# Causal mask of a row maximum moved from a matmul into VectorE's instruction, and bias rows fed as one full-height bf16 matmul per bank

## Chip, core and metric

One core of a Trainium2 chip runs one program. The metric is the device time of one execution in microseconds (us); a lower time is better. Times of before are the median of three runs. The engines are called PE (TensorE, matmuls; PEld is its weight load), DVE (VectorE), ACT (ScalarE), POOL (GpSimd) and SP (SyncE, which here issues the DMAs).

## What is computed

Eight graphs of 1024 nodes with 128 features pass through two layers. The biases of four products and the causal softmax are what the change touches:

```python
h = jnp.concatenate([X, agg], axis=-1)
out = jax.nn.relu(jnp.einsum('bnf,fo->bno', h, W) + b)           # L0 gnn, bias L0_gnn_b
...
logits = xf @ router_w.T + router_b                              # L0 ffn, routes each row to 1 of 32 experts
...
sx = jnp.einsum('bsh,ndh->bnsd', x, hl_w) + hl_b[None, :, None, :]   # L1 ffn, 4 heads of 32
q = jnp.einsum('bnsd,neod->bneso', sx, wq)                       # 4 experts a head
k, v = ...
causal = jnp.where(jnp.tril(jnp.ones((s, s), bool)), 0.0, -jnp.inf)
scores = jnp.einsum('bnesd,bntd->bnest', q, k) * d ** 0.5 + causal
att = jax.nn.softmax(scores, axis=-1)
...
hx = jnp.where(pm, 0.0, hx @ fc2_w.T + fc2_b)                    # last feed-forward
```

## The kernel before

The program has a setup block (constants, weights, a table of cosines), a block that normalises all rows into a DRAM table, ten bodies, and a final stage. A body is one pipeline over up to four graphs at once: `maps` is the graph in the attention maps of the second layer, `first` the next graph, in the first layer, `search` the one after it, whose neighbours are looked up, and `mixing` the one before, whose experts are mixed. Seven bodies run a `maps` and a `first` graph side by side; one has `first` without `maps`, one `maps` without `first`.

All engines walk the same list of slots (`SLOTS_ALL`), each with its own part of the work, and meet at semaphores alone. The slots of `maps` are fixed by `maps_jobs`: 12 projections (x3T, sxT, k, q, v, sxN), then 24 slots in which only the row maxima of the first pair of heads are made, then 8 pairs of 24 steps, each with a block of transposed scores (`scores`, L1005), its exponential on ACT (L1113), the weighted sums (`weighted`, L1021) and the row maxima of the next pair. The units of `first` and `search` are laid over the slots by `lay`. PE, DVE and ACT take their instructions in the order of the slots.

A row maximum ("max" job) is one tile of 128 queries by up to 512 keys. PE makes the scores in one of three PSUM banks (`ring_m`, L962). Where the tile holds the diagonal (`own`; widths 128, 256, 384 and 512), a second matmul with identb as its moving operand adds a mask of -1e30 above the diagonal to the last 128 columns (L965). DVE takes the maximum of each row (L1394) and so frees the bank. There are 12 such tiles a head, 8 of them `own`, so 16 masked maxima a pair. The mask that the exponentials need (`mask_exp`, L1007) is another matmul, which stays.

The q and k tiles of a pair are stacked in three parts by 12 DMAs each on SP's queue (`stack`, L739); the first maximum of a body waits for both stacks (L954 to L957).

Four products add a bias row by a matmul with one contraction row, `ones[1, 128]` by the bias row in fp32, for every tile of 128 nodes: gnn (L873 to L875, 8 tiles a graph), the router's logits (L882, L883, 8 tiles of 32 columns), sxN (L947, L948, 8 tiles) and fc2 in the final stage (L1702, L1703, 8 tiles). Each fp32 matmul is two instructions in the trace.

The final stage runs twice, with four graphs each, as 26 steps a graph (`POST`) in a fixed order over PE, ACT, DVE and POOL.

Of the kernel before, what the change touches and what calls it, by code (L numbers as in the profile page):

```python
# [7 lines left out]
BF16 = mybir.dt.bfloat16  # L8
# [261 lines left out]
def build(nc, a, out):  # L270


    with ExitStack() as ctx:
# [24 lines left out]
        mask_max = sb("mask_max", [P, P], BF16)  # L298
# [3 lines left out]
        b_gnn = sb("b_gnn", [1, C])  # L302
        w_route = sb("w_route", [P, E_MOE])
        b_route = sb("b_route", [1, E_MOE])
# [10 lines left out]
        b_hl_row = sb("b_hl_row", [1, P])  # L315
# [12 lines left out]
        b_fc2 = sb("b_fc2", [1, P])  # L328
# [70 lines left out]
        gT = wb("gT", [P, N])  # L399
# [6 lines left out]
        sxf = sxn[:, :, :, :].rearrange("p t n d -> p (t n d)")  # L406

# [13 lines left out]
        consts = sem("consts")  # L421
        act_step = sem("act_step")
# [113 lines left out]
        t_rel, times = (scratch[:, 2 + i, 0:NREL * TENC] for i in range(2))  # L536
        with nc.Block() as block:
            @block.sync
            def _(sp):
                for dst, src in (  # L540
                    (w_gnn[:, :, :], a["L0_gnn_W"].rearrange("(k p) o -> p k o", p=P)),
                    (b_gnn[:, :], a["L0_gnn_b"]), (w_route[:, :], a["L0_ffn_router_w"]), (b_route[:, :], a["L0_ffn_router_b"]),
# [6 lines left out]
                    (b_hl_row[:, :], a["L1_ffn_hl_b"]),  # L549
# [9 lines left out]
                for n in range(NH):  # L559
                    r = slice(D * n, D * (n + 1))  # L560
                    for dst, src in (
# [3 lines left out]
                        (b_fc1[r, :], a["L1_ffn_fc1_b"].rearrange("o p -> p o")), (b_fc2[:, r], a["L1_ffn_fc2_b"]),  # L565
# [5 lines left out]

            @block.gpsimd
            def _(pool):
                for t in (wq[:, :, :], wk[:, :], wv[:, :], w_fc1[:, :], w_fc2[:, :]):
                    nc.gpsimd.memset(t, 0.0)
                nc.gpsimd.memset(w_gate[:, :, :], 0.0).then_inc(consts, 1)
# [13 lines left out]
                for m in (ident, identb):  # L590
# [4 lines left out]
                                        base=0, pattern=[[-1, P]], channel_multiplier=1)  # L595
# [7 lines left out]
            def _(dve):  # L603
# [12 lines left out]
                dve.wait_ge(w_in, 16 * len(loads))  # L616

# [73 lines left out]
        def half_tiles(c):  # L691
            return range(HT * c, HT * (c + 1))
# [28 lines left out]
        def body(maps, first, search, mixing):  # L721
            with nc.Block() as block:
# [114 lines left out]
                def _(pe):  # L837
# [19 lines left out]
                    def first_unit(name):  # L857
# [9 lines left out]
                        elif kind == "gnn":  # L867
# [3 lines left out]
                            first_taken(pe, ("aggT", 1))  # L871
                            for k, t in enumerate(half_tiles(c)):
                                nc.tensor.matmul(dst[:, cols(k)], xT[:, cols(t)], w_gnn[:, 0, :], start=True, stop=False)  # L873
                                nc.tensor.matmul(dst[:, cols(k)], aT[:, cols(t)], w_gnn[:, 1, :], start=False, stop=False)
                                last = nc.tensor.matmul(dst[:, cols(k)], ones[:, :], b_gnn[:, :], start=False, stop=True)  # L875
                            last.then_inc(f_ready, 1)
                        elif kind == "logit":
                            dst = open_first(name)
                            first_taken(pe, ("x1T", 1))
# [964 lines left out]
```

## Time and profile before

| | |
|---|---|
| Median of three runs | 4237.54 us (4226.62 to 4238.07) |
| The profiled execution | 4207.35 us, its span 4205.7 us |
| Mean granted PE clock | 0.854 of full speed |
| Busy share of the span: PE, PEld, DVE, ACT, POOL | 75%, 46%, 59%, 35%, 24% |
| Mask matmuls of the maxima (L965) | 1024, 257.5 us busy |
| Row maxima on DVE (L1394) | 1536, 809.3 us busy |
| One-row bias matmuls (L875, L948, L1703, L883) | 128 instructions each; 41.7, 43.5, 46.8, 39.3 us busy |

How to read it: busy time is from the first to the last cycle of each instruction, and matmuls overlap, so the distance from one start to the next tells more of a matmul's price than its own length. The granted clock has two levels, 0.50 and 1.00 (1.2 and 2.4 GHz); a window that holds both shows a value between. "Idle before" is an engine's idle time ahead of an instruction and what ended it; "issue" means that nothing in the profile shows what it waited for.

### The profile page before, as it was taken

Reading aid. Unit: us, or ns where it says so; the run is one execution under the profiler, and the core shown is the slowest. Engines: PE = TensorE matmul, PEld = TensorE weight load, DVE = VectorE, ACT = ScalarE, POOL = GpSimd, SP = SyncE. Lnnn points to the kernel's source line nnn. Section 1 sums busy time; section 2 is a strip of 40 time slices with the busy share of each in tenths; the row PEclk is TensorE's granted clock in tenths of the full one; section 3 lists DMA queues with packets and bytes.
Section 4 is the critical chain, followed back from the end, with each engine's and each line's share of the span. In section 5 each row is a group of like instructions: output and inputs, shape, how many; then the busy total and the mean of one; then the engine's idle time right before and its main releaser. Section 6 shows DMA issues by size and latency. Waiting matters only on the chain. (4 is left out here: it accounts for less than half of the span.)

```text
span 4205.7 us, 49047 instructions
## 1 busy us (share of the span) xinstructions
PE 3165.1 (75%) x15968; PEld 1925.0 (46%) x15968; DVE 2482.0 (59%) x6293; ACT 1471.1 (35%) x2843; POOL 998.1 (24%) x861
## 2 busy tenths in 40 slices
PE   0016488987898788878887888878887899897537
PEld 0013354555455545544454555544555455554325
DVE  5445654766477557755675657664764264553686
ACT  0001313551355234532454235413551355254111
POOL 0525321123211232113222312131221000101454
PEclk9997759996999789987998799969996999798555
DMA  3435342313231323223321414141412020210120
GB/s 106 60 51 74 57 84 38 96 21 85 42 72 40 81 48 69 46 66 59 63 53 35 89 45 72 16 92 34 99 20 56 16 66 11 61 31 4 47 60 20
DMA packets 176514, 229.63 MB, mean 55 GB/s; under 512 B 41060, under 2 KB 132750, under 8 KB 176206
## 3 DMA queue, kind: packets, MB, share of 16 engines
q1 hardware_dynamic: 153038, 178.48, 15.4%
q0 software_dynamic: 23168, 47.49, 10.7%
q8 instruction: 139, 2.28, 0.2%
q14 instruction: 169, 1.38, 0.1%
HBM read 137.75 MB, written 25.17 MB: 39 GB/s over the span
## 5 line engine op out<-in xcount | busy, mean ns | idle before, releaser
L1394 DVE TENSOR_REDUCE mrow<-ring_m 128x1 f32<-128x512 f32 (+3 forms) x1536 | 809.3, 551 | 841.1 <-PE ring_m L965 545.5
L1113 ACT ACTIVATE probs<-pc 128x512 f32<-128x512 f32 (+3 forms) x1536 | 737.4, 493 | 1237.5 <-PE acc L1021 632.6
L802 POOL DMA_INDIRECT feats<-table,idx x724 | 713.1, 985 | 1899.2 <-DVE agg L1339 1242.1
L1005 PE MATMUL pc<-qs,ks 128*128 128x512 f32 (+3 forms) x1536 | 694.1, 460 | 101.0 <-ACT qs L1090 79.7
L962 PE MATMUL ring_m<-ks,qs 96*128 96x512 f32 (+3 forms) x1536 | 633.1, 440 | 71.7 <-DVE mrow L1394 55.6
L1021 PE MATMUL acc<-probs,values 128*64 128x512 f32 (+3 forms) x3072 | 616.5, 525 | 0.0
L1005 PEld LDWEIGHTS pc<-qs,ks 128*128 128x128 f32 x1536 | 301.8, 197 | 326.3 <-ACT probs L1113 154.6
L962 PEld LDWEIGHTS ring_m<-ks,qs 96*128 96x128 f32 x1536 | 333.2, 219 | 127.7 <-DVE mrow L1394 95.5
L831 POOL TENSOR_TENSOR outs<-outs,pad 128x1024 f32<-128x1024 f32 x32 | 68.2, 2131 | 1003.9 <-DVE outs L1425 1003.8
L854 PE MATMUL ring_f<-ident,xn 128*128 128x128 f32 x192 | 39.9, 358 | 347.3 <-DMA xn<-table 300.5
L1021 PEld LDWEIGHTS acc<-probs,values 128*64 128x64 f32 x3072 | 195.4, 142 | 230.6 <-issue 190.2
L965 PE MATMUL ring_m<-mask_max,identb 128*128 128x128 bf16 x1024 | 257.5, 251 | 0.0
L1007 PE MATMUL pc<-mask_exp,identb 128*128 128x128 bf16 x1024 | 239.2, 236 | 0.0
L1090 ACT ACTIVATE qs<-ring_m 32x512 fp32r<-32x512 f32 x256 | 138.5, 583 | 269.3 <-PE ring_m L973 267.6
L1130 ACT ACTIVATE adj<-adj,minus_half 128x1024 f32<-128x1024 int32 x64 | 73.4, 1147 | 408.3 <-DVE pri L1280 408.3
L896 PE MATMUL ring_f<-xT,w 128*128 128x512 f32 x256 | 154.1, 686 | 81.0 <-ACT scratch L1066 77.7
L854 PEld LDWEIGHTS ring_f<-ident,xn 128*128 128x128 f32 x192 | 30.1, 186 | 365.1 <-DMA xn<-table 308.2
L1339 DVE TENSOR_REDUCE agg<-feats 128x128 f32<-128x1024 f32 (+1 forms) x64 | 145.4, 2271 | 66.9 <-DMA feats<-table,idx 61.6
L965 PEld LDWEIGHTS ring_m<-mask_max,identb 128*128 128x128 bf16 x1024 | 109.7, 107 | 133.3 <-issue 88.1
L1007 PEld LDWEIGHTS pc<-mask_exp,identb 128*128 128x128 bf16 x1024 | 101.5, 99 | 128.1 <-issue 91.6
L1286 DVE MAX8 top<-pri 128x8 f32<-128x1024 f16 x128 | 156.2, 1220 | 0.9
L915 PE MATMUL ring_f<-xT,aT 128*128 128x512 f32 x256 | 149.9, 676 | 2.0 <-DVE aT L1226 1.6
(242 smaller groups left out, 4774.7 us busy)
## 6 DMA issues: line engine op xcount, KB each, us to landing
adj<-in_adj SPq DMA_DIRECT2D x128, 512.0 KB, 4.6
qs<-parts_h SPq DMA_DIRECT2D x192, 128.0 KB
qs<-probs SPq DMA_DIRECT2D x96, 128.0 KB
qs<-parts_l SPq DMA_DIRECT2D x96, 128.0 KB
feats<-table,idx POOLq DMA_INDIRECT x724, 4.3
x_d<-x SPq DMA_DIRECT2D x16, 512.0 KB, 4.7
ks<-parts_h SPq DMA_DIRECT2D x64, 128.0 KB, 2.4
scratch<-in_x SPq DMA_DIRECT2D x8, 512.0 KB, 5.9
```

What stands on the lines that cost most here:

```text
L802: nc.gpsimd.indirect_dma_start(feats[h][:, slot - h * HALF[0], :], None, table[:, :], bass.IndirectOffsetOnAxis(ap=idx[:, t, slot:slot + 1 ...
L896: nc.tensor.matmul(dst[:, :], w1[:, cols(c)], xT[:, bank(half)], start=True, stop=False)
L915: nc.tensor.matmul(dst[:, :], aT[:, cols(i)], xT[:, bank(c)], start=True, stop=True).then_inc(f_ready, 1)
L962: last = nc.tensor.matmul(dst[:, 0:w], qs[e % 2][0:96, n, cols(i)], ks[0:96, n, c * HALF_N:c * HALF_N + w], start=True, stop=not own)
L965: last = nc.tensor.matmul(dst[:, w - P:w], identb[:, :], mask_max[:, :], start=False, stop=True)
L1005: last = nc.tensor.matmul(pc[k % 2][:, 0:w], ks[:, n, cols(j)], qs[p // 2 % 2][:, n, s0:s0 + w], start=True, stop=not own)
L1007: last = nc.tensor.matmul(pc[k % 2][:, 0:P], identb[:, :], mask_exp[:, :], start=False, stop=True)
L1021: nc.tensor.matmul(acc[64 * g:64 * g + 64, s0 - c * HALF_N:s0 - c * HALF_N + w], v, probs[k % PROBS][:, 0:w], start=(j == 0), stop=(j == H ...
L1113: nc.scalar.activation(probs[k % PROBS][:, 0:w], pc[k % 2][:, 0:w], ACT.Exp, scale=SCALE).then_inc(pr_ready, 1)
L1286: did_s(nc.vector.max(top[:, t, 8 * r:8 * r + 8], pri[r % 2][:, :]))
L1339: nc.vector.tensor_reduce(dst, feats[h][:, 0:slots, :].rearrange("p s c -> p c s"), AX.X, ALU.max).then_inc(feats_free, 1)
L1394: nc.vector.tensor_reduce(mrow[:, g, i, c:c + 1], src[:, 0:w], AX.X, ALU.max).then_inc(m_vec, 1)
```

## The change

Three things are changed.

The masked maxima lose their second matmul. `mask_max` becomes 512 columns wide, zero but for the last 128, and DVE adds it and takes the row maximum in one instruction, `tensor_tensor_reduce`, that writes the masked scores back into the PSUM bank and the maximum into `mrow`. Tiles without the diagonal keep `tensor_reduce`. Each masked maximum has one matmul less; nothing else moves.

The biases become tiles of 128 rows in bf16, zero but for three rows, which hold three parts of the fp32 bias (its bf16 rounding, the rounding of the rest, and the rest of that), repeated over the columns of a bank. One matmul with `ones_b` (128 by 128 ones in bf16) opens each bank with the bias, and the products accumulate on it. A graph has 7 such matmuls in place of 32 one-row ones.

The setup splits the biases on DVE in five steps and copies the parts into place with 60 DMAs on SP's queue, and SP waits for them at the end of the block. `gT` shares the memory of `sxn`, so ACT waits for the store of `sxn` before it first writes `gT`.

```diff
-        b_gnn = sb("b_gnn", [1, C])
+        b_gnn = sb("b_gnn", [P, HALF_N], BF16)
...
-        mask_max = sb("mask_max", [P, P], BF16)
+        mask_max = sb("mask_max", [P, HALF_N], BF16)
+        ones_b = sb("ones_b", [P, P], BF16)
...
+                sp.wait_ge(bias_split, 1)
+                spreads = [(b_gnn, "gnn"), (b_route, "route"), (b_hl_row, "hl"), (b_fc2, "fc2")]
+                for tile, which in spreads:
+                    at = bias_at[which]
+                    n = at.stop - at.start
+                    reps = tile.shape[1] // n
+                    for row, part in enumerate(bias_parts):
+                        for rep in range(reps):
+                            sp.dma_start(tile[row:row + 1, rep * n:(rep + 1) * n], part[:, at]).then_inc(stored, 16)
+                copies = sum(3 * tile.shape[1] // (bias_at[which].stop - bias_at[which].start) for tile, which in spreads)
+                sp.wait_ge(stored, 16 * copies)
...
+                for t in (b_gnn, b_route, b_hl_row, b_fc2):
+                    nc.gpsimd.memset(t[:, :], 0.0)
+                nc.gpsimd.memset(ones_b[:, :], 1.0)
...
+                step(nc.vector.tensor_copy(bias_parts[0], bias_row))
+                step(nc.vector.tensor_tensor(bias_row, bias_row, bias_parts[0], ALU.subtract))
+                step(nc.vector.tensor_copy(bias_parts[1], bias_row))
+                step(nc.vector.tensor_tensor(bias_row, bias_row, bias_parts[1], ALU.subtract))
+                nc.vector.tensor_copy(bias_parts[2], bias_row).then_inc(bias_split, 1)
...
+                            nc.tensor.matmul(dst[:, :], ones_b[:, :], b_gnn[:, :], start=True, stop=False)
                             for k, t in enumerate(half_tiles(c)):
-                                nc.tensor.matmul(dst[:, cols(k)], xT[:, cols(t)], w_gnn[:, 0, :], start=True, stop=False)
-                                nc.tensor.matmul(dst[:, cols(k)], aT[:, cols(t)], w_gnn[:, 1, :], start=False, stop=False)
-                                last = nc.tensor.matmul(dst[:, cols(k)], ones[:, :], b_gnn[:, :], start=False, stop=True)
+                                nc.tensor.matmul(dst[:, cols(k)], xT[:, cols(t)], w_gnn[:, 0, :], start=False, stop=False)
+                                last = nc.tensor.matmul(dst[:, cols(k)], aT[:, cols(t)], w_gnn[:, 1, :], start=False, stop=k == HT - 1)
...
-                            last = nc.tensor.matmul(dst[:, 0:w], qs[e % 2][0:96, n, cols(i)], ks[0:96, n, c * HALF_N:c * HALF_N + w],
-                                                    start=True, stop=not own)
-                            if own:
-                                last = nc.tensor.matmul(dst[:, w - P:w], identb[:, :], mask_max[:, :], start=False, stop=True)
-                            last.then_inc(m_ready, 1)
+                            nc.tensor.matmul(dst[:, 0:w], qs[e % 2][0:96, n, cols(i)], ks[0:96, n, c * HALF_N:c * HALF_N + w],
+                                             start=True, stop=True).then_inc(m_ready, 1)
...
                         elif kind == "gT":
+                            if name[1] == 0 and name[2] == 0:
+                                act.wait_ge(stored, 16)
...
-                            w = (i % HT + 1) * P if c == i // HT else HALF_N
-                            nc.vector.tensor_reduce(mrow[:, g, i, c:c + 1], src[:, 0:w], AX.X, ALU.max).then_inc(m_vec, 1)
+                            if c == i // HT:
+
+                                w = (i % HT + 1) * P
+                                nc.vector.tensor_tensor_reduce(out=src[:, 0:w], in0=src[:, 0:w], in1=mask_max[:, HALF_N - w:], scale=1.0,
+                                                               scalar=-3.4e38, op0=ALU.add, op1=ALU.max,
+                                                               accum_out=mrow[:, g, i, c:c + 1]).then_inc(m_vec, 1)
+                            else:
+                                nc.vector.tensor_reduce(mrow[:, g, i, c:c + 1], src[:, :], AX.X, ALU.max).then_inc(m_vec, 1)
```

The logits, sxN and fc2 are changed as gnn is.

Where the order of instructions is concerned, the change shows at two places. The first is PE at the end of the projections of a body: the last tiles of sxN (w_hl by osb, with the bias from b_hl_row), followed by the first maxima (ks by qs, with mask_max). Before:

```order
L947 MATMUL ring_m<-w_hl,osb 128x128
L948 MATMUL ring_m<-b_hl_row,ones 128x128
L962 MATMUL ring_m<-ks,qs 128x128
L965 MATMUL ring_m<-mask_max,identb 128x128
L962 MATMUL ring_m<-ks,qs 128x256
L965 MATMUL ring_m<-mask_max,identb 128x128
L962 MATMUL ring_m<-ks,qs 128x384
```

And with the change:

```order
L978 MATMUL ring_m<-b_hl_row,ones_b 128x512
L980 MATMUL ring_m<-w_hl,osb 128x128 x4
L994 MATMUL ring_m<-ks,qs 128x128
L994 MATMUL ring_m<-ks,qs 128x256
L994 MATMUL ring_m<-ks,qs 128x384
L994 MATMUL ring_m<-ks,qs 128x512 x2
```

The bias goes from behind each tile to ahead of the bank, once for four tiles, and the maxima follow each other with no mask between them.

The second place is SP's queue in the setup, behind the last weight (w_gate); scratch holds the split biases, and the rows that issue no transfer belong to the end of the block and to the barrier. Before:

```order
L568 DMA b_fc<-in_L_ffn_fc_b 1x32
L568 DMA w_gate<-in_L_ffn_gate_w 32x4x4
L537 UNCONDITIONAL_BRANCH
L482 ISA
L646 UNCONDITIONAL_BRANCH
L649 DMA table<-scratch 8x128
```

And with the change:

```order
L579 DMA scratch<-in_L_ffn_fc_b 1x32
L579 DMA w_gate<-in_L_ffn_gate_w 32x4x4
L591 DMA b_gnn<-scratch 1x16x8 x12
L591 DMA b_route<-scratch 1x16x2 x24
L591 DMA b_hl_row<-scratch 1x16x8 x12
L591 DMA b_fc<-scratch 1x16x8 x12
L547 UNCONDITIONAL_BRANCH
```

Sixty copies now stand between the last weight and the end of the block.

## Rows read from the trace of the kernel before

**Rows 1.** Windows: start:end, length, busy (count) of PE, PEld, DVE, ACT, POOL, PEclk, DMA, GB/s
```profile
1429.40:1449.00 19.60, 19.56 (x82) 15.65 (x82) 5.81 (x11) 1.32 (x4) 0.00 (x0) 0.67 0.71 169
1449.00:1454.20 5.20, 5.20 (x17) 3.51 (x16) 3.94 (x12) 0.00 (x0) 0.00 (x0) 0.51 0.00 0
1454.20:1469.90 15.70, 10.28 (x34) 6.61 (x33) 15.26 (x53) 2.44 (x4) 7.92 (x8) 0.50 0.32 97
1469.90:1478.90 9.00, 9.00 (x33) 7.97 (x33) 1.74 (x4) 0.00 (x0) 6.85 (x8) 0.50 0.26 51
...
1490.70:1840.00 349.30, 301.55 (x1684) 175.16 (x1684) 220.28 (x553) 163.97 (x324) 72.79 (x69) 0.96 0.23 48
4099.00:4141.50 42.50, 42.36 (x120) 28.13 (x120) 16.62 (x25) 6.39 (x6) 13.43 (x5) 0.54 0.00 0
```

**Rows 2.** Timeline of PE, projections: start, length, engine, line, tiles, count
```profile
1431.29 0.80 PE L873 MATMUL ring_f<-w_gnn,xT 128*128 128x128 f32 x2
...
1433.16 0.80 PE L873 MATMUL ring_f<-w_gnn,xT 128*128 128x128 f32 x2
...
1436.91 3.78 PE L942 MATMUL ring_m<-wv,sT 128*128 128x128 f32 x16
...
1449.85 0.80 PE L947 MATMUL ring_m<-w_hl,osb 128*128 128x128 f32 x2
...
1451.29 0.80 PE L947 MATMUL ring_m<-w_hl,osb 128*128 128x128 f32 x2
...
1454.19 0.47 PE L962 MATMUL ring_m<-ks,qs 96*128 96x128 f32 x1
```

**Rows 3.** Timeline of SP's queue in the same body: start, length of issue
```profile
1435.57 8.20 SPq L739 DMA_DIRECT2D qs<-probs  x12
```

**Rows 4.** The page, DMA issues: count, size of each, median us to landing
```profile
ks<-parts_h SPq DMA_DIRECT2D x64, 128.0 KB, 2.4
```

**Rows 5.** Timeline of PE in the last body, its first maximum
```profile
3624.30 0.45 PE L962 MATMUL ring_m<-ks,qs 96*128 96x128 f32 x1 [5.94 <-issue]
```

**Rows 6.** Timeline of DVE, the first step on sxN of the body above
```profile
1448.82 0.69 DVE L1387 TENSOR_SCALAR pad<-ring_m 128x512 bf16<-128x512 f32 x1 [11.11 <-PE ring_m L948]
```

**Rows 7.** Timeline of PE in the long stage, clock at 1.00
```profile
1521.52 0.40 PE L962 MATMUL ring_m<-ks,qs 96*128 96x512 f32 x1
...
1521.80 0.48 PE L1005 MATMUL pc<-qs,ks 128*128 128x512 f32 x1
1522.12 0.40 PE L962 MATMUL ring_m<-ks,qs 96*128 96x512 f32 x1
1522.45 1.94 PE L1021 MATMUL acc<-probs,values 128*64 128x512 f32 x8
...
1531.89 0.48 PE L962 MATMUL ring_m<-ks,qs 96*128 96x512 f32 x1
1532.21 0.40 PE L1005 MATMUL pc<-qs,ks 128*128 128x512 f32 x1
...
1532.49 0.42 PE L962 MATMUL ring_m<-ks,qs 96*128 96x384 f32 x1
...
1532.92 1.94 PE L1021 MATMUL acc<-probs,values 128*64 128x512 f32 x8
```

**Rows 8.** Groups by line and form on DVE: count, busy us, mean ns, idle before
```profile
L1394 DVE TENSOR_REDUCE mrow<-ring_m 128x1 f32<-128x512 f32 x768 | 517.8, 685 | 411.4 <-PE ring_m L962 257.0 <-PE ring_m L965 139.9 <-issue 11.4
...
L1237 DVE CUSTOM_DVE_ANT_0 scratch<-ring_f,edge 128x512 f32<-128x512 f32 x128 | 85.8, 684 | 12.3 <-PE ring_f L915 12.3
...
L1394 DVE TENSOR_REDUCE mrow<-ring_m 128x1 f32<-128x128 f32 x256 | 73.1, 286 | 288.7 <-PE ring_m L965 276.9 <-PE ring_m L962 11.4
```

**Rows 9.** Timeline of DVE in the setup: after the weights, and the next block
```profile
26.96 1.11 DVE L620 TENSOR_SCALAR scratch<-time_w 128x64 f32<-128x64 f32 x5 [15.83 <-DMA w_gate<-in_L_ffn_gate_w]
...
34.66 0.17 DVE L644 MEMSET scratch<- 8x128 f32 x1 [1.30 <-PEq L483]
```

**Rows 10.** Timeline of SP's queue in the setup, a one-row load
```profile
2.08 0.29 SPq L556 DMA_DIRECT2D b_route<-in_L_ffn_router_b  x1
```

More of the change, by code:

```diff
@@ L406, in build @@
         sxf = sxn[:, :, :, :].rearrange("p t n d -> p (t n d)")
+        gT = sxf
         ring_m = [work.enter_context(nc.psum_tensor(f"ring_m{i}", [P, HALF_N], F32)) for i in range(MAPS_BUFS)]
@@ L421, in build @@
         consts = sem("consts")
+        bias_split = sem("bias_split")
         act_step = sem("act_step")
@@ L536, in build @@
         t_rel, times = (scratch[:, 2 + i, 0:NREL * TENC] for i in range(2))
+        bias_at, bias_w = {}, 0
+        for bias_name, bias_n in (("gnn", C), ("route", E_MOE), ("hl", P), ("fc2", P)):
+            bias_at[bias_name] = slice(bias_w, bias_w + bias_n)
+            bias_w += bias_n
+        bias_row = scratch[0:1, 1, 0:bias_w]
+        bias_parts = [scratch[0:1, 1, 512 + 256 * i:512 + 256 * i + bias_w // 2].bitcast(BF16) for i in range(2)]
+        bias_parts.append(scratch[0:1, 2, 512:512 + bias_w // 2].bitcast(BF16))
         with nc.Block() as block:
@@ L879, in first_unit @@
                             first_taken(pe, ("x1T", 1))
+                            nc.tensor.matmul(dst[:, 0:T * E_MOE], ones_b[:, :], b_route[:, :], start=True, stop=False)
                             for t in range(T):
                                 o = dst[:, t * E_MOE:(t + 1) * E_MOE]
[L882 to L883 removed]
+                                last = nc.tensor.matmul(o, xT[:, cols(t)], w_route[:, :], start=False, stop=t == T - 1)
                             last.then_inc(f_ready, 1)
@@ L945, in maps_job @@
                             dst = open_maps(name)
+                            nc.tensor.matmul(dst[:, :], ones_b[:, :], b_hl_row[:, :], start=True, stop=False)
                             for k, t in enumerate(half_tiles(name[1])):
-                                nc.tensor.matmul(dst[:, cols(k)], x3T[:, cols(t)], w_hl[:, :], start=True, stop=False)
-                                last = nc.tensor.matmul(dst[:, cols(k)], ones[:, :], b_hl_row[:, :], start=False, stop=True)
+                                last = nc.tensor.matmul(dst[:, cols(k)], x3T[:, cols(t)], w_hl[:, :], start=False, stop=k == HT - 1)
                             last.then_inc(m_ready, 1)
@@ L1701, in _ @@
                                 ts = slice(t * P, (t + 1) * P)
-                                nc.tensor.matmul(dst[:, ts], h1[i][:, ts], w_fc2[:, :], start=True, stop=False)
-                                last = nc.tensor.matmul(dst[:, ts], ones[:, :], b_fc2[:, :], start=False, stop=True)
+                                if t % HT == 0:
+                                    nc.tensor.matmul(dst[:, t * P:(t + HT) * P], ones_b[:, :], b_fc2[:, :], start=True, stop=False)
+                                last = nc.tensor.matmul(dst[:, ts], h1[i][:, ts], w_fc2[:, :], start=False, stop=t % HT == HT - 1)
                         else:
```

18 lines of the change are left out of this document (8 added, 10 removed).

## The prediction

> **What bounds the kernel now.** I read the page first, then a table of windows over one graph, then the timelines of the stages that the change touches. Over the whole span TensorE (PE) is the busiest engine, but that share is a mean over stages with different bounds, so the table of windows [rows 1] takes one graph apart. From 1429.4 to 1454.2 us PE is busy in 24.76 of 24.80 us, while VectorE (DVE) has work for 9.75: the projections of one graph's attention (v, sxN) and the gnn products of the next graph run through PE alone. From 1454.2 to 1469.9 DVE is the full one (15.26 of 15.70). From 1469.9 to 1478.9 PE is full again (9.00 of 9.00) and DVE all but idle: that is the router's logits. From 1490.7 on PE is busy in 301.55 of 349.30 us (86%) and DVE in 63%. In one stretch of the final stage, which runs once for each of two groups of four graphs, PE is busy in 42.36 of 42.50 us.
>
> The clock column says more. In the projections, in the window of DVE, in the logits and in the final stage it reads 0.50 to 0.67, in the long stage 0.96. At 1449.0 it has fallen to the lower of its two levels (1.2 GHz, against 2.4) while PE was busy without a gap; the work there is pairs of a 128-row product and a one-row bias product.
>
> **What a one-row bias costs.** In the timeline at the low level [rows 2] a gnn tile (two products and a bias) repeats every 1433.16 - 1431.29 = 1.87 us, an sxN tile (a product and a bias) every 1451.29 - 1449.85 = 1.44 us. The sixteen instructions of v, eight products with no bias between them, take 3.78 us, so 0.24 each and 0.47 a product. A product and a bias in turn take 1.44, not 2 x 0.47, so the alternation costs another 0.5 a tile. Without it a bank of gnn is 8 x 0.47 = 3.8 us plus one bf16 pass of 512 columns, 512 / 1.2 GHz = 0.43 us, so 4.2 instead of 4 x 1.87 = 7.5. A bank of sxN is 4 x 0.47 + 0.43 = 2.3 instead of 5.8. The logits are 8 x 0.47 + 0.21 = 4.0 instead of 9.0. I price all of it at the low level.
>
> **Projections of the seven bodies that have both stages.** From 1429.4 on PE would need 4.2 + 3.8 + 4.2 + 2.3 + 2.3 = 16.8 us and reach the first maximum (L962) at 1446.2 instead of 1454.19. What is late next is SyncE's copy of the stacked q: twelve transfers issued from 1435.57 for 8.20 us [rows 3], each landing 2.4 us later if they are like those of k [rows 4], so at 1446.2 as well. In the last body, with no gnn beside it, PE already stands still 5.94 us ahead of that first maximum [rows 5]; nothing is won there. DVE follows: it waits 11.11 us for sxN's bias before its stretch begins [rows 6], so the full stretch moves forward whole. Gain 1454.2 - 1446.2 = 8 us, times 7: **56 us**.
>
> **Logits.** 9.0 - 4.0 = 5.0 us in each of 8 graphs, and DVE has nothing to do meanwhile: **40 us**. The first body has gnn without sxN: 2 x 3.3 = 6.6, taken as **6 us**.
>
> **Final stage (fc2).** The 42.50 us hold three graphs' fc2, eight tiles of 1.44 us each, 11.5 us. With two bf16 passes each is 8 x 0.47 + 2 x 0.43 = 4.6, so 21 us could go from PE. Of the 21.5 that would remain DVE needs 16.62 and POOL 13.43 in a chain of their own, so I take two thirds, 14 us a group: **28 us**, with 10 and 42 as ends.
>
> **The mask in the maximum.** There are 16 masked maxima in each pair of heads, 8 pairs, 8 graphs: 1024. The 16 of the first pair lie in the window that DVE bounds; there PE's saving is worth nothing. The other 112 a graph lie in the long stage, 896 in all. The matmul's record overstates it, as the timeline at the high level shows [rows 7]. A 512-column maximum with its mask reaches the next score product after 1521.80 - 1521.52 = 0.28 us; one without a mask after 1532.21 - 1531.89 = 0.32. There the mask hides a weight load, and taking it out costs 0.04. Ahead of the weighted sum (L1021) it is 0.43 us with the mask, for only 384 columns, and 0.33 without: 0.10 to win. These are the ends; I take the middle, 0.03 us, times 896, times PE's share of 0.86: **23 us** (-31 to 77).
>
> On DVE the row maximum becomes an add and maximum in one instruction that writes its sum back to PSUM. The kernel has that instruction already, with its sum to SBUF: 684 ns for 512 columns, against 685 for the plain row maximum [rows 8]. So I take 0. A saving is excluded, since the same columns are read. For a PSUM output there is no row; the upper end is that the 512 columns take twice as long (a rival below).
>
> **Setup.** This is paid. The block of constants ends when DVE has finished; DVE starts when the last weight lands, at 26.96, and the next block's first instruction is at 34.66 [rows 9], 1.3 us after it ends at 33.4. Now DVE first splits the row of 416 values in five steps. A step of 64 columns takes 1.11 / 5 = 0.22 us there; 352 columns more at 1.04 ns (below) make it 0.59, so 2.9 us. SyncE then issues 60 small copies, which nothing covers after 33.4. The issue of a one-row load took 0.29 us [rows 10], one of the stacked q 8.20 / 12 = 0.68. I take 0.40, nearer the small one: 26.96 + 2.9 + 24 + 2.4 for the landing = 56.3, **23 us later** (16 to 40). The larger fills on POOL lie before the last weight lands and cost nothing; without that cover they would be some 2 us. The semaphore that ScalarE now waits for ahead of gT belongs to the store of sxn, which is issued right behind sxN, more than 48 slots ahead; if it were late, ScalarE's exponentials would queue behind it. The tile shared by gT and sxf moves no work.
>
> **Sum.** 56 + 40 + 6 + 28 + 23 - 23 = 130 us. The profiled execution took 4207.35 us and would take 4077; it is 0.7% below the median of the three runs, 4237.54. The same 130 off the median gives **4107 us**.
>
> **The clock, weighed against a rule.** The Trainium skill (TensorE: Matmul & The Clock Gate, Part 1) says that the throttled state is the default, that activity releases the throttle and an idle stretch puts it back. The trace differs at 1449: low with 5.20 of 5.20 us busy. By the rule alone the new bias passes, which replace work with no idle time in it, would leave the clock as it is and the sum at 130 us; by the trace they may raise it (the first rival, 181 us). The sum is priced at the low level.
>
> **Rivals.**
> - *The clock stays up* once the one-row products are gone. For it: it fell among them. Against: PE now waits for the stacked q and then for DVE. Price: the logits at the high level save another 2 us in 8 graphs, the first 6 us of the long stage run at twice the speed (3 us in 7), the final stage 7 us a group: 51 more, 4056 us. Chance 0.13.
> - *The projections give nothing back*, because DVE, full from 1454 to 1470, had its end set by something else (its own search steps). Against: it waits 11.11 us for PE just before. 4107 + 56 = 4163 us. Chance 0.15.
> - *A thinner stream lowers the clock in the long stage.* Without masks PE has more gaps. The clock of 0.96 means the low level for 8% of the time; if that doubled, 0.08 of 7 x 349 us would run at half speed, with 0.86 of it PE's: 0.08 x 2443 x 0.5 x 0.86 = 84 us, 4191 us. Chance 0.06. The rule of the Trainium skill (TensorE: Matmul & The Clock Gate, Part 1) on idle stretches speaks for this one.
> - *Slower: DVE's write back into the bank that it reads.* If reading and writing one bank cannot overlap, the column part, (685 - 286 ns over 384 columns [rows 8]) 1.04 ns each, is paid twice: 0.33 us for the mean of 320 columns. In the window that DVE bounds all 16 count, 5.3 us in 8 graphs, 43; in the long stage 896 x 0.33 = 296, half of it on the path: 148. 4107 + 191 = 4298 us. It turns the gain into a loss from 130 / (128 + 448) = 0.23 us a masked maximum on. For it: no row shows a PSUM output. Against: an instruction of two inputs is as fast as one of one. Chance 0.08.
>
> **How the numbers follow.** The forecast has 0.58. Its own range is 4065 to 4150 (42 down, of the 54 + 14 us that the better ends of mask and final stage would add; 43 up, with the setup at 40 and half of the mask's worse end). The range 4045 to 4175 adds the first two rivals and leaves out the last two, 0.14. Under 0.3%, 13 us, a measurement of this kernel can't tell a difference from none. The first four cases are faster, 0.92; I take 0.02 off for several terms at their bad ends at once, so faster has 0.90, within 0.3% has 0.03, and slower 0.07, most of the last rival.
>
> **What would show it.** Right: no matmul with the maximum's mask; the masked maximum on DVE within 50 ns of the plain one; logits of about 4 us; the first maximum some 2.4 us behind the last issue of the stacked q, with PE waiting for it; the second block of the program about 23 us later. Wrong: PE still reaches the first maximum last; the masked maximum near 1 us at 512 columns; a lower clock in the long stage; a setup longer by 40 us.

## The result, and the profile after

The changed kernel took 4122.44 us (median of 4 runs, 4094.43 to 4128.54) against 4232.08 us (4 runs of before beside it): 0.9733 of the time, 95% interval 0.968 to 0.9786. That is 109.6 us less; the forecast was 4107, range 4045 to 4175. The profiled execution took 4094.43 us, its span 4092.8, against a span of 4205.7 before: 113 us less, where the sum gave 130.

Windows of one graph and of the final stage, as [rows 1] (start:end, length, busy (count) of PE, PEld, DVE, ACT, POOL, PEclk, DMA, GB/s):

```profile
1432.00:1442.40 10.40, 10.40 (x68) 10.20 (x68) 7.03 (x14) 1.32 (x4) 0.00 (x0) 0.75 0.89 217
1442.40:1449.10 6.70, 0.19 (x2) 0.00 (x0) 4.44 (x13) 0.00 (x0) 0.00 (x0) 0.87 0.91 213
1449.10:1464.90 15.80, 10.13 (x28) 6.35 (x28) 14.93 (x61) 2.44 (x4) 8.41 (x9) 0.50 0.29 86
...
1480.00:1829.30 349.30, 300.66 (x1572) 172.87 (x1571) 223.19 (x664) 163.07 (x324) 77.16 (x73) 0.93 0.25 49
3985.00:4028.00 43.00, 23.60 (x94) 14.84 (x94) 36.77 (x62) 11.07 (x11) 23.41 (x9) 0.78 0.00 0
```

PE has done gnn, v and sxN in 10.4 us at a mean clock of 0.75, and then stands still for 6.7 us. The first 349.3 us of the long stage keep PE busy for 300.66 us, hardly less than the 301.55 of before, though 112 mask matmuls are gone from it; the clock reads 0.93 instead of 0.96. In the final stage DVE is now the fullest engine (36.77 of 43.00), and the clock of this stretch reads 0.78, where it read 0.54 before.

Timeline of PE at the end of the projections, as [rows 2], and SP's queue, as [rows 3]:

```profile
1438.21 0.38 PE L904 MATMUL ring_f<-b_gnn,ones_b 128*128 128x512 bf16 x1
...
1441.32 0.38 PE L978 MATMUL ring_m<-b_hl_row,ones_b 128*128 128x512 bf16 x1
1441.54 1.05 PE L980 MATMUL ring_m<-w_hl,osb 128*128 128x128 f32 x8
1449.14 2.80 PE L994 MATMUL ring_m<-ks,qs 96*128 96x128 f32 x6 [6.55 <-issue]
...
1464.14 3.46 PE L915 MATMUL ring_f<-w_route,xT 128*128 128x32 f32 x16
```
```profile
1438.73 8.48 SPq L771 DMA_DIRECT2D qs<-probs  x12
```

The last copy of the stacked q is issued by 1447.2, and the first maximum starts 1.9 us later, at 1449.14, with PE idle before it. The profile shows no landing for these copies; those of k take 2.4 us [rows 4]. The logits' products take 3.46 us, 3.63 with their bias; products and biases together took 9.0 before.

DVE, by line and form (count, busy us, mean ns, idle before), as [rows 8], and a piece of its timeline:

```profile
L1431 DVE TENSOR_REDUCE mrow<-ring_m 128x1 f32<-128x512 f32 x512 | 350.8, 685 | 252.1 <-PE ring_m L994 238.5 <-issue 11.4
L1427 DVE CUSTOM_DVE_ANT_0 ring_m<-ring_m,mask_max 128x512 f32<-128x512 f32 x256 | 177.8, 695 | 141.0 <-PE ring_m L994 140.3
...
L1427 DVE DVE_READ_ACCUMULATOR2_ANT mrow<- 128x1 f32 x1024 | 143.7, 140 | 0.0
```
```profile
1451.55 0.69 DVE L1427 CUSTOM_DVE_ANT_0 ring_m<-ring_m,mask_max 128x512 f32<-128x512 f32 x1
1452.16 0.14 DVE L1427 DVE_READ_ACCUMULATOR2_ANT mrow<- 128x1 f32 x1
1452.16 0.16 DVE L1193 TENSOR_SCALAR nv<-nv 128x8 f32<-128x8 f32 x1
...
1452.65 0.68 DVE L1431 TENSOR_REDUCE mrow<-ring_m 128x1 f32<-128x512 f32 x1
1453.25 0.15 DVE L1198 TENSOR_TENSOR ra<-ra,nv 128x8 f32<-128x8 f32 x1
```

The masked maximum takes 695 ns, the plain one 685. A second instruction reads out the accumulator for 140 ns, but the next one starts with it, at 1452.16: from start to next start the masked maximum takes 0.61 us, the plain one 0.60.

SP's queue and DVE in the setup, as [rows 9] and [rows 10]:

```profile
29.36 7.55 SPq L591 DMA_DIRECT2D b_gnn<-scratch  x12
36.95 15.44 SPq L591 DMA_DIRECT2D b_route<-scratch  x24
52.44 7.54 SPq L591 DMA_DIRECT2D b_hl_row<-scratch  x12
60.02 7.54 SPq L591 DMA_DIRECT2D b_fc<-scratch  x12
```
```profile
69.86 0.17 DVE L676 MEMSET scratch<- 8x128 f32 x1 [34.27 <-PEq L485]
```

The 60 copies are issued from 29.36 to 67.56, 0.63 us each, and the second block starts 35.2 us later than at 34.66.

Where the 113 us come from, stage by stage in the two traces (stages are cut at PE's first gnn product or its bias, its first maximum, and its first and last score product of a graph):

| stage | forecast | measured |
|---|---|---|
| start of the first gnn (296.2 to 330.7): the setup | -23 | -34.6 |
| first body, from gnn to the next gnn | 6 + 5 | 7.9 (gnn 6.9, logits 5.4, the rest -4.4) |
| gnn to the first maximum, 7 bodies | 56 | 58.1 |
| first maximum to first scores, 8 bodies (7 logits) | 35 | 43.0 |
| long stages, first to last score, 8 bodies | 23 | 2.7 |
| after the last score: final stage | 28 | 36.6 |
| the short pieces between | 0 | -0.7 |
| sum | 130 | 113.0 |

Two rows are off by more than ten: the long stages, which gave back next to nothing for their masks, and the setup.

### The profile page after: what moved, and what is told of

It reads as the page before. It is cut to its first block and busy times, and to the rows that moved or that the text cites. A ratio compares the mean times of both kernels' runs of the same rounds, so it can differ in the third digit from the quotient of the medians.

```text
span 4092.8 us, 47190 instructions
## 1 busy us (share of the span) xinstructions
PE 2907.0 (71%) x14488; PEld 1735.8 (42%) x14488; DVE 2516.1 (61%) x7322; ACT 1468.1 (36%) x2843; POOL 1004.0 (25%) x866
## 3 DMA queue, kind: packets, MB, share of 16 engines
q1 hardware_dynamic: 154958, 178.49, 15.9%
## 5 line engine op out<-in xcount | busy, mean ns | idle before, releaser
L1427 DVE CUSTOM_DVE_ANT_0 ring_m<-ring_m,mask_max 128x128 f32<-128x128 f32 (+3 forms) x1024 | 498.6, 498 | 558.2 <-PE ring_m L994 542.9
L1034 PE MATMUL pc<-qs,ks 128*128 128x512 f32 (+3 forms) x1536 | 685.8, 454 | 109.1 <-ACT qs L1121 80.9
L1050 PE MATMUL acc<-probs,values 128*64 128x512 f32 (+3 forms) x3072 | 631.1, 535 | 0.0
L1431 DVE TENSOR_REDUCE mrow<-ring_m 128x1 f32<-128x512 f32 x512 | 350.8, 685 | 252.1 <-PE ring_m L994 238.5
L928 PE MATMUL ring_f<-xT,w 128*128 128x512 f32 x256 | 165.1, 731 | 85.4 <-ACT scratch L1095 82.3
L958 PE MATMUL ring_f<-xn,scratch 128*128 128x128 f32 x1024 | 139.0, 293 | 9.6 <-ACT scratch L1100 8.5
```

Of the source, the lines that this page charges most:

```text
L928: nc.tensor.matmul(dst[:, :], w1[:, cols(c)], xT[:, bank(half)], start=True, stop=False)
L1034: last = nc.tensor.matmul(pc[k % 2][:, 0:w], ks[:, n, cols(j)], qs[p // 2 % 2][:, n, s0:s0 + w], start=True, stop=not own)
L1050: nc.tensor.matmul(acc[64 * g:64 * g + 64, s0 - c * HALF_N:s0 - c * HALF_N + w], v, probs[k % PROBS][:, 0:w], start=(j == 0), stop=(j == H ...
L1427: nc.vector.tensor_tensor_reduce(out=src[:, 0:w], in0=src[:, 0:w], in1=mask_max[:, HALF_N - w:], scale=1.0, scalar=-3.4e38, op0=ALU.add, o ...
L1431: nc.vector.tensor_reduce(mrow[:, g, i, c:c + 1], src[:, :], AX.X, ALU.max).then_inc(m_vec, 1)
```

## The experiments

The table has every run; the ratio is to the runs of before that were timed beside it on the same chip (their median was 4230 us for e1 to e8 and 4221.97 for e9 and e10). "Low" is the time in the long stages of the first seven bodies at the lower level of PE's clock (1.2 GHz), from the profiled execution. A window's clock tells it too: 2 x (1 - PEclk) x length.

| kernel | median us | ratio, 95% interval | low, us |
|---|---|---|---|
| before | 4232.08 | 1 | 215.6 |
| changed | 4122.44 | 0.9733 (0.968 to 0.9786) | 338.6 |
| e1_bias_only | 4121.15 | 0.9742 (0.971 to 0.9773) | 264.6 |
| e2_plain_max | 4115.36 | 0.973 (0.9696 to 0.9764) | 375.2 |
| e3_zero_mask | 4124.71 | 0.9752 (0.9721 to 0.9783) | 271.6 |
| e4_early_bias | 4089.45 | 0.9659 (0.9625 to 0.9693) | 353.3 |
| e5_mask_only | 4224.67 | 0.9985 (0.9962 to 1.0009) | 305.2 |
| e6_stack_act | 4074.88 | 0.9637 (0.9608 to 0.9666) | 321.4 |
| e7_fc2_rows | 4111.59 | 0.9728 (0.9702 to 0.9754) | 335.6 |
| e8_stack_act_pe_mask | 4073.65 | 0.9638 (0.9613 to 0.9662) | 261.1 |
| e9_heads_first | 4051.57 | 0.9583 (0.9538 to 0.9628) | 361.0 |
| e10_heads_pe_mask | 4046.11 | 0.9575 (0.9529 to 0.9622) | 235.7 |

### Where the mask's gain went: e1, e2, e3

e1 gives the mask back to PE and the plain maximum to DVE, on top of the new biases:

```diff
-                            nc.tensor.matmul(dst[:, 0:w], ..., start=True, stop=True).then_inc(m_ready, 1)
+                            last = nc.tensor.matmul(dst[:, 0:w], ..., start=True, stop=not own)
+                            if own:
+                                last = nc.tensor.matmul(dst[:, w - P:w], identb[:, :], mask_max[:, :], start=False, stop=True)
+                            last.then_inc(m_ready, 1)
```

> The changed kernel with the mask of the maxima back on PE and the plain row maximum on DVE; only the bias part of the change is left. In the changed kernel the first 64 pair stretches of the long stages together took 2.7 us less than before, with 126 us more at the lower clock (215.6 to 338.6 us in the seven bodies with a first graph or a search). Theory 1: each pair is 0.77 us faster without its 16 mask matmuls (a fit over the 64 stretches, 49 us), and the clock, which falls more often because PE now stands idle in their place, takes 46 us back. By it this kernel takes the same time as the changed one within 12 us (4110 to 4134), with about 215 us at the lower clock in the long stages of the first seven bodies. Theory 2: the bias part itself makes the clock fall more often in the long stage; then it stays near 339 us and this kernel is 30 to 50 us slower than the changed one. Theory 3: the extra 0.14 us on DVE after each masked maximum (1024 reads of the accumulator, 143.7 us) lies on the path; then this kernel is faster than the changed one by 20 us or more in the long stages.

e2 takes the mask from both engines. It leaves out the mask of the maxima, so its output is not the reference's; only its time is of use:

```diff
-                            if c == i // HT:
...
-                                nc.vector.tensor_tensor_reduce(out=src[:, 0:w], in0=src[:, 0:w], in1=mask_max[:, HALF_N - w:], ...
+                            w = (i % HT + 1) * P if c == i // HT else HALF_N
+                            nc.vector.tensor_reduce(mrow[:, g, i, c:c + 1], src[:, 0:w], AX.X, ALU.max).then_inc(m_vec, 1)
...
-                                nc.scalar.activation(..., ACT.Exp, scale=SCALE).then_inc(pr_ready, 1)
+                                nc.scalar.activation(..., ACT.Exp, scale=0.01).then_inc(pr_ready, 1)
```

> The changed kernel with no mask in the maxima at all: PE as in the changed kernel, DVE with the plain row maximum, so without the 1024 reads of the accumulator. It leaves out the mask of the maxima, and its exponentials use a scale of 0.01, so that the sums stay finite; no instruction else differs. Theory 1 (PE thinner, clock lower): the same time as the changed kernel within 12 us, with some 340 us at the lower clock in the long stages of the first seven bodies. Theory 3 (DVE's extra 0.14 us lies on the path): 30 to 60 us faster than the changed kernel.

e3 keeps DVE's masked maximum and puts a matmul that adds zeros where the mask's was on PE:

```diff
-                            nc.tensor.matmul(dst[:, 0:w], ..., start=True, stop=True).then_inc(m_ready, 1)
+                            last = nc.tensor.matmul(dst[:, 0:w], ..., start=True, stop=not own)
+                            if own:
+                                last = nc.tensor.matmul(dst[:, w - P:w], identb[:, :], mask_max[:, 0:P], start=False, stop=True)
+                            last.then_inc(m_ready, 1)
```

> The changed kernel with the second matmul of each masked maximum put back on PE, adding zeros (the first 128 columns of the widened mask), while DVE still adds the mask: PE has its old stream, DVE its new one. Theory 1: PE pays the 49 us again and gets the clock back: some 215 us at the lower clock in the long stages of the first seven bodies, and the time of the changed kernel within 12 us. Theory 3: the time of the kernel with the bias part alone plus 20 us or more, since DVE has its extra 0.14 us again, whatever the clock. If the clock stays near 339 us here, a thinner PE stream is not what lowers it.

All three take the time of the changed kernel: 4121.15, 4115.36 and 4124.71 us. So the new biases alone bring the whole gain, and neither engine's part of the mask has a price that shows in the total. Theory 3 falls: without the accumulator reads (e2) nothing is won.

The low clock tells why. Long stage of the second body (to which the largest share of the extra low time falls), windows of before, of the changed kernel, e1 and e3, in this order:

```profile
1050.80:1391.90 341.10, 300.78 (x1663) 173.23 (x1663) 214.14 (x532) 161.67 (x319) 70.77 (x68) 0.96 0.25 49
```
```profile
1041.40:1394.90 353.50, 311.04 (x1550) 173.74 (x1551) 217.39 (x644) 161.30 (x319) 74.48 (x73) 0.89 0.26 48
```
```profile
1052.70:1395.00 342.30, 300.97 (x1663) 175.05 (x1663) 214.09 (x533) 161.56 (x319) 74.89 (x72) 0.96 0.27 50
```
```profile
1057.40:1402.10 344.70, 303.37 (x1662) 174.77 (x1662) 216.83 (x644) 161.43 (x319) 74.87 (x72) 0.95 0.27 49
```

With 113 matmuls fewer PE is busy longer, at a clock of 0.89. With the zero matmuls of e3 the clock is back at 0.95, whatever DVE does. (It is not back in full: theory 1 had some 215 us of low clock for e1 and e3, and they have 264.6 and 271.6.) Over all twelve profiles the two kinds do not overlap: the five with a second matmul on PE (before, e1, e3, e8, e10) have 215.6 to 271.6 us of low clock, mean 249.7, the seven without 305.2 to 375.2, mean 341.5. Their seven long stages take the same time: 2398.4 and 2398.9 us in the mean. A least-squares fit over the twelve gives 0.34 us of length for each us of low clock, and 31 us for the second matmuls at an equal clock; 31 over 784 of them is 0.04 us each. 92 us more of low clock cost 0.34 x 92 = 31 us.

The traces also show both sides in shorter stretches. The score products cut a long stage into stretches, from the first one of a pair of heads to the first one of the next pair; seven of them hold 16 masked maxima each. The sixth of the seventh body ran at the upper level from end to end in all twelve profiles. Windows of before, of the changed kernel and e3:

```profile
3477.42:3513.30 35.88, 32.17 (x204) 19.96 (x205) 20.04 (x50) 20.14 (x39) 0.00 (x0) 1.00 0.05 15
```
```profile
3406.20:3441.21 35.01, 31.13 (x188) 19.44 (x189) 20.80 (x66) 20.12 (x39) 0.00 (x0) 1.00 0.05 16
```
```profile
3433.18:3469.10 35.92, 32.14 (x204) 19.95 (x205) 20.84 (x66) 20.12 (x39) 0.00 (x0) 1.00 0.05 16
```

The five kernels with the second matmul take 35.85 to 35.92 us here, the seven without it 34.95 to 35.01: 0.9 us less for 16 masks, 0.056 each, with DVE's mask (35.01) or without any (34.95, e2). Seventeen stretches ran at the upper level in kernels of both kinds; fourteen of them show 0.8 to 1.1 us, three nothing or the reverse. A fit over all 588 stretches of the seven bodies, with a length of its own for each of the 49, gives 0.70 us for 16 masks, 34 us in all, and 0.38 us for each us of low clock, 35 us for the 92. The gain is there, and the clock takes it back.

Timeline of PE in the changed kernel, where it falls to the lower level in the long stage:

```profile
1553.39 1.13 PE L928 MATMUL ring_f<-xT,w 128*128 128x512 f32 x2 [1.03 <-ACT scratch L1095]
...
1558.38 1.12 PE L928 MATMUL ring_f<-xT,w 128*128 128x512 f32 x2 [1.41 <-ACT scratch L1095]
...
1561.62 2.08 PE L928 MATMUL ring_f<-xT,w 128*128 128x512 f32 x2 [0.94 <-ACT scratch L1095]
1563.63 0.60 PE L929 MATMUL ring_f<-adj,spread 32*128 32x512 bf16 x1
```

Here the experts of the next graph go back and forth between PE and ACT, and PE waits 0.9 to 1.4 us for each. The pair of matmuls that takes 1.12 us at 1558.38 takes 2.08 at 1561.62, so the clock has fallen to the lower level between them. PE waited at the same slots of before too, 0.94 to 1.27 us, and there the clock stays at 1.00. The Trainium skill (TensorE: Matmul & The Clock Gate, A second HAM failure mode: psum-queue depth-cycling) tells of a kernel whose clock swings to and fro because the engine is idle for a moment between groups of matmuls. The trace agrees in part: the clock falls among such waits here, while before, with waits of up to 1.27 us, it does not. That fewer matmuls lower the clock is shown by e3; why nearly the same waits bring it down in one stream and not in the other stays open.

### The mask alone: e5

The mask part on top of the kernel before:

```diff
-                                last = nc.tensor.matmul(dst[:, w - P:w], identb[:, :], mask_max[:, :], start=False, stop=True)
...
+                                nc.vector.tensor_tensor_reduce(out=src[:, 0:w], in0=src[:, 0:w], in1=mask_max[:, HALF_N - w:], ...
```

> The kernel before with the mask part of the change alone (the mask in DVE's instruction, gT in the memory of sxn); the biases stay one-row matmuls. Theory 1: in the long stages the time that the mask matmuls give back goes to the clock, which is low for 290 to 390 us there instead of 215.6; those stages keep their length within 12 us. Ahead of them, in the window that DVE fills, sixteen accumulator reads of 0.14 us a graph come on top, 18 us over eight graphs, if that window is still DVE's. So 4218 to 4255 us, no faster than before. The prediction's step (a mask is worth 0.03 us in the long stage, nothing elsewhere): 23 us faster, about 4207.

4224.67 us, a ratio of 0.9985: no gain that can be told, and the 23 us of the forecast (0.9946) lie outside the interval. The low clock rose from 215.6 to 305.2 us. The 18 us that theory 1 added for the window behind the first maximum are not there: it takes 36.5 us as before, since a masked maximum has the pitch (start to next start) of a plain one.

### The setup: e4

```diff
+                for dst, src in [(bias_row[:, bias_at["gnn"]], a["L0_gnn_b"]), ...
+                    sp.dma_start(dst, src).then_inc(bias_in, 16)
...
+                dve.wait_ge(bias_in, 16 * (3 + NH))
...
             def _(act):
+                act.wait_ge(consts, 1)
+                act.wait_ge(bias_split, 1)
+                for tile, which in ((b_gnn, "gnn"), (b_route, "route"), (b_hl_row, "hl"), (b_fc2, "fc2")):
...
+                        act.dma_start(tile[row:row + 1, :].rearrange("o (r n) -> o r n", n=n),
+                                      part[:, at].rearrange("o (r n) -> o r n", r=1).broadcast_to([1, reps, n])).then_inc(stored, 16)
```

> The changed kernel with another setup: the bias rows are loaded first, DVE splits them while the weights are still on their way, and ACT's queue copies the parts into place with 12 transfers whose source repeats the row, in place of 60 on SP's queue behind the last weight. If the 35 us by which the second block starts later (34.66 to 69.86) are the issue of the 60 copies and nothing later gives them back, the second block starts at 33 to 37 us, and the time is 30 to 36 us below the changed kernel (about 4088). If the first body or the table absorbs a later start, less than 15 us.

Timelines of ACT's queue and of DVE in the setup:

```profile
13.65 2.40 ACTq L668 DMA_DIRECT2D b_gnn<-scratch  x3
16.08 1.96 ACTq L668 DMA_DIRECT2D b_route<-scratch  x3
...
37.52 0.17 DVE L679 MEMSET scratch<- 8x128 f32 x1 [1.30 <-PEq L486]
```

The second block starts at 37.52, just past the 37 that was expected (DVE waits 1.5 us longer for the last weight than before, and ACT's table load now stands behind its copies), and the time is 4089.45 us, 33 us below the changed kernel's median. The copies cost their issue, and nothing later gave it back.

### The final stage: e7

fc2's bias as one-row matmuls again, on top of e4:

```diff
-                                if t % HT == 0:
-                                    nc.tensor.matmul(dst[:, t * P:(t + HT) * P], ones_b[:, :], b_fc2[:, :], start=True, stop=False)
...
+                                last = nc.tensor.matmul(dst[:, ts], ones[:, :], b_fc2_row[:, :], start=False, stop=True)
```

> The early bias rows with fc2's bias as one-row matmuls again (64 in the final stage, twice): everything ahead of the final stage stays. If the 36.6 us by which the final stage became shorter all come from fc2, this takes 4125 us (36 us over the 4089.45 of the early bias rows). By the prediction's term, 28 us over. If the final stage became shorter for another reason (a higher clock, the mask), less than 15 us over.

From the last score on, this kernel takes 342.8 us, e4 306.4 and before 343.1: the 36 us are fc2's. The spans differ by 30.9 us (4108.9 and 4078.0), since e7's long stages happen to be 8 us shorter, and the medians by 22. It is the stage in the traces that tells the first answer of the expectation from the second; the medians alone would not.

### What holds the first maximum: e6, e8, e9, e10

e6 takes the first stacked q from SP's queue to ACT's, on top of e4; e8 is the same with the mask on PE:

```diff
+                        if maps is not None and slot and ("q", 0, 1) in maps_jobs(slot - 1):
+                            maps_taken(act, ("q", 0, 1))
...
+                                    act.dma_start(qs[0][D * g:D * (g + 1), n, :].bitcast(F32), ...).then_inc(stacked[1], 16)
```

> The changed kernel with the early bias rows and the twelve transfers of a body's first stacked q on ACT's queue, ahead of v, in place of SP's queue behind those of k. If their landing is what holds the first maximum (PE stands still for 6.55 us ahead of it), the first maximum comes 5 to 7 us earlier in each of 8 bodies, and the time is 40 to 56 us below that of the early bias rows alone (4089.45): 4033 to 4050. If the idle time there is also what lowers the clock, the low stretch of 37.5 us that begins with it goes too, the stretch from the first maximum to the first scores is shorter by some 5 us, and the time is 4000 to 4020. If DVE or the stack of k holds the first maximum instead, or ACT's copies of v come too late, less than 16 us.

> As the run with the first stacked q on ACT's queue, but with the mask of the maxima back on PE and the plain maximum on DVE. Theory 1: the mask is worth nothing here either, so the same time within 12 us. If the window behind the first maximum is now DVE's, this one is up to 18 us faster, as it has no accumulator reads there.

Timelines of ACT and its queue, and of PE, in e6:

```profile
1407.06 13.04 ACTq L1138 DMA_DIRECT2D qs<-probs  x12
1420.14 1.21 ACT L1115 ACTIVATE values<-ring_m 128x256 f32<-128x256 f32 x4 [13.54 <-issue]
...
1420.85 0.61 PE L981 MATMUL ring_m<-b_hl_row,ones_b 128*128 128x512 bf16 x1 [7.05 <-ACT values L1115]
```

The last answer of the expectation came true: the twelve issues take 13.04 us on ACT's queue (8.48 on SP's), ACT's copies of v queue behind them, and PE waits 7.05 us for those. The first maximum comes only 1.5 us earlier (the mean of seven bodies), the scores behind it 0.3, and the median is 15 us below e4, within the spread of the two. e8 takes the same time. The Trainium skill (DMA: Bandwidth & Descriptors, Issuing engines are not separate DMA queues) says that several issuing engines save nothing but the time of the issue, as all share the same DMA engines. The trace agrees as far as the issue goes, and even of that little was saved: the 24 issues of k and q end 15.4 us after the first begins on two queues (e6) and 17.4 on one (e4), as an issue of q took 1.09 us on ACT's queue in place of 0.71.

e9 leaves all copies on SP's queue and changes their order; e10 is e9 with the mask on PE:

```diff
-                                stack(job, (ks, stacked[0]), (0, 0, 1))
+                                stack(job, (ks, 0), (0, 0, 1), (0, 1))
...
+                                stack(job, (qs[e % 2], 1 + e % 2), (0, 1, 0), (0, 1))
+                                if e == 0:
+                                    stack(("k", 1), (ks, 0), (0, 0, 1), (2, 3))
+                                stack(job, (qs[e % 2], 1 + e % 2), (0, 1, 0), (2, 3))
...
+                                both = (stacked, stacked_b)[p % 2]
+                                if p < 2:
+                                    pe.wait_ge(both[0], 16 * 6)
```

> The changed kernel with the early bias rows, and SP's queue in another order: the six copies of k and the six of q for heads 0 and 1, which the first pair of maxima reads, go first and have semaphores of their own; the twelve for heads 2 and 3 follow, and the second pair's maxima wait for them. Twelve issues of 0.6 to 0.7 us from 1430 on end near 1438.5 and land near 1441, ahead of PE's last sxN product (1442.4 in the changed kernel, whose first maximum is at 1449.1). If the landing alone holds the first maximum, it comes 6.6 us earlier in each body: 8 x 6.6 = 53 us below the early bias rows alone (4089.45), 4037. If DVE is next, it is free of its copies of sxN at 1446.9 and takes the first maximum at 1449.6 in the changed kernel, so 2.7 us a body: 22 us, 4067. If the clock falls because of the idle time of 6.55 us ahead of the first maximum, the low stretch of 37.5 us that begins there is gone or shorter; if it falls in the DVE-bound window anyway, it stays. If nothing comes of it, over 4080.

> The same with the mask of the maxima back on PE and the plain maximum on DVE. Now that the first maximum no longer waits for a copy, DVE fills the window behind it: 16 accumulator reads of 0.14 us a graph less there would make this one up to 18 us faster than the run with the mask on DVE. If the mask is worth nothing in that window either, the same within 12 us.

Timelines of PE and DVE in e9:

```profile
1406.22 0.30 PE L1002 MATMUL ring_m<-ks,qs 96*128 96x128 f32 x1
1406.74 0.39 PE L1002 MATMUL ring_m<-ks,qs 96*128 96x256 f32 x1 [0.22 <-DVE sxn L1431]
1410.87 0.77 PE L1002 MATMUL ring_m<-ks,qs 96*128 96x384 f32 x2 [3.74 <-DVE sxn L1431]
```
```profile
1410.14 0.68 DVE L1431 COPY sxn<-ring_m 128x512 f32<-128x512 f32 x1
1410.73 0.29 DVE L1439 CUSTOM_DVE_ANT_0 ring_m<-ring_m,mask_max 128x128 f32<-128x128 f32 x1
```

PE now runs from sxN into the first maximum without a gap, 6.1 to 7.6 us earlier than in e4 (4.4 in the first of the seven bodies), and stops at the third, because DVE's copies of sxN come first, with its work on gnn between them. That is the second answer of the expectation. From the first gnn product to the first scores the seven windows lost 18.5 us in all (319.7 to 301.1; 317.7 in e6); the span fell by 22.6. The median fell by 38 us to 4051.57, and by 30 when each is set against the runs of before beside it. The seven long stages, whose sum differs by up to 26 us between the twelve profiles (2384.2 to 2410.6), leave that difference uncertain. The low stretch behind the first maximum stays (34.1 us, from 1411.7, in place of 37.5). e10 is no different from e9 in time. Both beat the changed kernel: 4051.57 and 4046.11 us.

## Why the prediction was right, and where it missed

**Projections (56; 58.1).** The step held: the copy of the stacked q came to be last, 17.1 us after gnn's start, where 16.8 was worked out, and PE stood still for it. PE's own 16.8 us were wrong, 10.4 in the trace: the clock rose to the upper level at about 1437, within v, with no gap on PE, so the first rival happened in this stretch. It was worth nothing, because the copy held the end (e9 shows what PE's earlier end is worth once it does not). That the size came out so near is luck in part: PE's end and the copy's landing had been worked out to the same 1446.2, and only the second of them held. The seven bodies were not alike: the first gained 15.9 us, the sixth 3.3, the others 7 to 9.

**Logits (40; 43) and the first gnn (6; 6.9).** Right: 3.63 us in place of 4.0, 5.4 less in each of 8 graphs. What the first body lost afterwards, 4.4 us before the next gnn, was not foreseen. All ten profiles with the new biases show such a loss (242.2 to 249.6 us for this body, where 238.0 would be left); its cause stays open. The windows from the first maximum to the first scores lost some 5 us more than their seven logits; it is not the mask, as e5 keeps their length (268.4 us, 267.1 before).

**Final stage (28; 36.6).** The mechanism was right; the size was too small. The 21 us that could go are those of the three graphs whose fc2 lies in the window of 42.50 us; a group has four, so by the same prices 28 could go, and I took 14 because of the chain over DVE and POOL. 18.3 us a group came. From the start of the first fc2 to the end of the fourth, the second group went from 54.8 to 28.3 us, and what lies behind it grew by 7.5 (50.1 to 57.6). The clock helped, as the first rival has it for this stage: fc2 with its bias takes PE 2.4 us a graph where it is high, 4.0 to 4.4 where it is low.

**The mask on PE (23; 2.7).** This is the step that failed. The price at an equal clock was of the right order, 0.04 us a mask by the fits against 0.03 x 0.86 = 0.026. But I took the clock of the long stage as given. The third rival, a thinner stream that lowers the clock there, was put at 0.06 and 84 us (0.08 x 2443 = 195 us more of low clock, at 0.43 each); it happened, with 92 us at 0.34 to 0.38, so 31 to 35 us, and cancelled the term. That e3 brings the clock back with matmuls that add zeros shows the mechanism, and the equal long stages of five and seven profiles its size; the 2.7 us of one pair of profiles would not, as single profiles differ by up to 26.

**The mask on DVE (0; 0).** Right, within 10 ns, and the rival with the slow write back into the PSUM bank did not happen. I had not counted the accumulator read, although the 512-column instruction of before has one as well; it lies under the start of the next instruction.

**Setup (-23; -34.6).** The mechanism was right and the size wrong: 0.63 us an issue, where I took 0.40, near a load from DRAM, between 0.29 and 0.68. The copies from SBUF to SBUF that the same queue already issued, 0.68 each, were the nearer row.

**The rival of a projection held by DVE** did not happen with the change, but is the next bound, as e9 shows.

**The sum (130; 113).** It came near because misses of both signs met: setup and masks came out 32 us worse, the final stage and the logits' windows 17 better.

## What to carry to other kernels

- A busy share says how much of a gap can be filled, not what becomes of it. Where PE already waits for another engine at every step, taking work off PE may lower its clock, and the clock may take back what was saved; ask for the clock of the stretch in both profiles before crediting a matmul's pitch.
- Small setup copies cost one issue each on their queue. Issue them early, while the loads that everything waits for are still on their way, and let the source repeat the row.
- When a stage gives back what was forecast, look at once at what ended it: here a queue of copies, then DVE. Reordering the copies by who needs them first took 18.5 us out of the windows ahead of the scores, a second queue 2.

## What the runs showed of the hardware that was not expected

- With 784 small bf16 matmuls removed from seven long stages, PE's clock was low for 305 to 375 us there, with them for 216 to 272, in twelve profiles without overlap. The bias part alone seems to add some 45 us too (before has 215.6, e1, e3 and e8 261 to 272), but before stands on one profile, and e10 has 235.7.
- The clock rose in the middle of PE's gapless v products (about 1437: the clock of 0.75 over 10.4 us makes 5.2 us at the lower level), after it had been low through the equally gapless gnn products; before, it fell at 1449 out of a stream without a gap [rows 1].
- The issue of a copy between SBUF tiles took 0.63 to 0.71 us alone on SP's queue, 1.09 us on ACT's queue while SP's was issuing as well.
- The accumulator read of DVE's combined instruction shows 0.14 us of its own, but lies under the start of the next instruction: the pitch is 0.61 us, against 0.60 for the plain maximum.
